# Value projection: two of three split products side by side, second half added by VectorE

### What does this kernel compute?

```python
x = x + 0.5 * ffn(layernorm(x))          # ffn: relu^2 up/down, plus a routed expert product, own layer norm
h = layernorm(x)                         # x is (1, 2048, 256)
Q, K, V = h @ Wq.T, h @ Wk.T, h @ Wv.T   # 16 heads of 16
x = x + softmax(causal(Q @ K.T / 4)) @ V @ Wo.T
x = x + 0.5 * ffn(layernorm(x))
```

### Which lines change?

The two halves of the value weights lie side by side in one tile. For each of the two blocks of 128 input columns one product of the high rows with both halves fills all 512 columns of the bank, and a second adds the low rows times the high weights to the first 256. ScalarE copies the first half as before; VectorE then adds the bank's second half to V, and that addition is what now gives the bank back. Its place in the list is that of the value tile.

```diff
-        wp = [[at(f"wp{m}{k}", 118.0625 + 4 * m + 2 * k, [P, KC, D], F32R) for k in range(2)] for m in range(3)]
+        wp = [[at(f"wp{m}{k}", 118.0625 + 4 * m + 2 * k, [P, KC, D], F32R) for k in range(2)] for m in range(2)]
+        wv = at("wv", 126.0625, [P, 2, KC, D], F32R)
+        wp.append([wv[:, 0], wv[:, 1]])
...
-                    nc.scalar.copy(V[:, t, :, 0:DH], ps[:, bank_of(event), 0:D].rearrange("p (h d) -> p h d", h=H)).then_inc(v_done, 1)
+                    nc.scalar.copy(V[:, t, :, 0:DH], ps[:, bank_of(event), 0:D].rearrange("p (h d) -> p h d", h=H)).then_inc(v_copied, 1)
...
+                elif kind == "v":
+                    c, j = what
+                    t = TC * c + j
+                    v_.wait_ge(v_copied, t + 1)
+                    nc.vector.tensor_tensor(V[:, t, :, 0:DH], ps[:, bank_of(event), D:2 * D].rearrange("p (h d) -> p h d", h=H), V[:, t, :, 0:DH],
+                                            ALU.add).then_inc(v_done, 1)
...
-                    product(ps[:, bank_of(event), 0:D], lambda a, k: xt[a][:, k, P * j:P * j + P], lambda b, k: wp[2][b][:, k, :],
-                            range(KC)).then_inc(vj_done, 1)
+                    halves = ps[:, bank_of(event), :].rearrange("p (a n) -> p a n", a=2)
+                    for k in range(KC):
+                        nc.tensor.matmul(halves, xt[0][:, k, P * j:P * j + P], wv[:, :, k, :], start=(k == 0), stop=False, skip_group_check=True)
+                        mm = nc.tensor.matmul(halves[:, 0], xt[1][:, k, P * j:P * j + P], wv[:, 0, k, :], start=False, stop=(k == KC - 1),
+                                              skip_group_check=True)
+                    mm.then_inc(vj_done, 1)
```

More of the change, by code:

```diff
@@ L491, in build @@
         pj_done, part_h, rest_done, part_m, part_l = (sem(n) for n in ("pj_done", "part_h", "rest_done", "part_m", "part_l"))
-        vj_done, v_done = sem("vj_done"), sem("v_done")
+        vj_done, v_copied, v_done = sem("vj_done"), sem("v_copied"), sem("v_done")
         parts_stored = sem("parts_stored")
```

### What does the profiler show before the change?

One profiled execution on the slowest core, in us unless ns is written; L12 is line 12 of the kernel. 1 busy time (PEld: TensorE's weight loads), 2 busy tenths in 40 slices (PEclk: granted clock), 3 DMA queues, 4 the chain that ended last, 5 costly groups with the idle time before them and its releaser, 6 DMA issues.

```text
span 279.1 us, 6017 instructions; the slowest of 8 cores (276.1 to 279.1 us)
## 1 busy us (share of the span) xinstructions
PE 259.3 (93%) x2292; PEld 199.7 (72%) x2292; DVE 178.2 (64%) x514; ACT 131.7 (47%) x295; POOL 43.2 (15%) x110
## 2 busy tenths in 40 slices
PE   7999999999989999999799989899999999879893
PEld 7988887879876788866488868675556454447782
DVE  0445579534767566887458996448977889952223
ACT  2377145962325762216751045564557554347520
POOL 5001200016000052000044531031111101120100
PEclk9999999999999999999999999999999999999998
DMA  5999111398860227700019820439200000000001
GB/s 119 349 215 190 71 33 46 93 195 193 133 113 1 75 71 145 127 0 2 0 29 205 153 40 2 115 115 186 43 4 2 2 2 2 0 4 4 2 0 38
DMA packets 15820, 21.76 MB, mean 78 GB/s; under 512 B 3056, under 2 KB 14064, under 8 KB 15408
## 3 DMA queue, kind: packets, MB, share of 16 engines
q1 hardware_dynamic: 15792, 21.38, 35.0%
HBM read 15.48 MB, written 3.80 MB: 69 GB/s over the span
## 4 chain that ended last, share of the span: by engine, by line
PE 66%; DVE 13%; SPq 6%; issue 5%; DMA 5%; ACT 4%; POOL 0%; DVEq 0%; ACTq 0%; POOLq 0%
PE ps L1176 23%; PE ps L1250 18%; PE ps L1364 7%; PE ps L1318 6%; DMA mask<-in_need_row 5%; PE ps L1348 5%; DVE ps L982 3%; PE ps L1308 2%; PE ps L1168 1%; SPq L616 1%; PE ps L1344 1%; DVE stat L1043 1%; DVE y L1041 1%; DVE yh L1049 1%; ACT relu L823 1%
## 5 line engine op out<-in xcount | busy, mean ns | idle before, releaser
L1250 PE MATMUL ps<-wd,hT 128*128 128x256 f32 x256 | 58.1, 380 | 0.0
L1176 PE MATMUL ps<-xT,wall 128*128 128x512 f32 x192 | 51.8, 415 | 0.7 <-DVE mxp L982 0.6
L1250 PEld LDWEIGHTS ps<-wd,hT 128*128 128x128 f32 x256 | 48.0, 190 | 6.2
L982 DVE CUSTOM_DVE_ANT_0 ps<-ps,mask 128x512 f32<-128x512 f32 x64 | 43.5, 702 | 2.8 <-PE ps L1318 2.6
L1176 PEld LDWEIGHTS ps<-xT,wall 128*128 128x128 f32 x192 | 35.9, 189 | 8.6 <-DVE mxp L982 0.9
L895 ACT ACTIVATE pr<-ps 128x512 f32<-128x512 f32 (+3 forms) x64 | 28.2, 498 | 19.9 <-PE ps L1348 19.6
L1318 PE MATMUL ps<-K,Q 128*128 128x512 bf16 (+1 forms) x64 | 24.7, 388 | 2.6 <-DVE mxp L982 0.9
L1348 PE MATMUL ps<-Q,K 128*128 128x128 bf16 (+6 forms) x384 | 26.2, 206 | 0.0
L1086 DVE TENSOR_REDUCE mxp<-ps 128x1 f32<-128x512 f32 x32 | 21.6, 689 | 6.8 <-PE ps L1318 6.3
L1176 PE MATMUL ps<-wall,xT 128*128 128x264 f32 (+1 forms) x132 | 24.7, 324 | 0.8 <-ACT moe L833 0.5
L1348 PEld LDWEIGHTS ps<-Q,K 128*128 128x128 bf16 x384 | 22.0, 98 | 4.4
(11 more groups left out here) (124 smaller groups left out, 379.1 us busy)
## 6 DMA issues: line engine op xcount, KB each, us to landing
k_parts_d<-parts SPq DMA_DIRECT2D x8, 384.0 KB, 3.1
K<-k_parts_d SPq DMA_DIRECT2D x4, 768.0 KB, 9.0
raw_x<-in_xT SPq DMA_DIRECT2D x8, 256.0 KB, 6.4
K<-ones SPq DMA_DIRECT2D x4, 512.0 KB, 5.9
K<-k_parts_d SPq DMA_DIRECT2D x4, 512.0 KB, 11.6
raw_u<-in_up_w SPq DMA_DIRECT2D x4, 256.0 KB, 6.4
wd<-in_down_w SPq DMA_DIRECT2D x1, 1024.0 KB, 8.6
x<-in_x SPq DMA_DIRECT2D x2, 512.0 KB, 8.0
```

Of the source, the lines that this page charges most:

```text
L982: return nc.vector.tensor_tensor_reduce(scores, scores, mask[:, first:first + w], 1.0, LOWEST, ALU.add, ALU.max, dst)
L1176: mm = nc.tensor.matmul(dst, lhs(a, k), rhs(b, k), start=(n == 0), stop=(n == 3 * len(chunks) - 1))
L1250: mm = nc.tensor.matmul(ps[:, bank_of(ring), 0:D], hid[:, i, P * j:P * j + P], wd[:, i, :], start=(i == 0), stop=(i == IC - 1))
```

### How fast was the old version?

| what | value |
|---|---|
| median of 3 runs | 282.33 us (281.05 to 282.56) |
| profiled execution | 280.86 us, span 279.1 us |
| TensorE (PE) busy | 259.3 us, 93% |
| weight load (PEld) busy | 199.7 us, 72% |
| VectorE (DVE) busy | 178.2 us, 64% |
| ScalarE (ACT) busy | 131.7 us, 47% |
| chain that ended last | PE 66%, DVE 13%, SPq 6%, issue 5%, DMA 5%, ACT 4% |

### What did the forecast say?

TensorE was taken to set the pace where the change acts (busy 93% of the span, VectorE 64%). Terms -1.8 + 1.8 + 2.4 + 0.3 = +2.7 us, added to 282.3, gave 285.0 us, between 282.8 and 287.0.

### Did it help?

The kernel now needs 2.2% more time.

The changed kernel took 287.44 us (median of 4 runs, 286.58 to 289.66) against 281.69 us for the kernel before (median of 4). The ratio is 1.0216, with a 95% interval of 1.0147 to 1.0286: about 5.75 us slower. This ratio and those of the experiments leave slow runs out (cores slowed as a group, or over 1.5% above the fastest run of the same kernel), and each is taken against the kernel before as it ran beside. The forecast had been 285.0 us, between 282.8 and 287.0. The direction came true; the loss was twice the forecast one.

A forecast was written before the change was run, and what follows sets the result against it.

The forecast's parts named there:

- The large halt in the score stage: Score stage: the fourth tile's addition delays the last chunk's normalization, so TensorE waits about 2.4 us at the transposes.
- The chunks: First two chunks: longer bank waits at the third tile and a late down product cost 0.9 us each, 1.8 us together.
- The gain of the products: Value tiles: two 512-wide and two 256-wide products replace six 256-wide, saving 0.11 us a tile, 1.8 us over sixteen.
- The small terms: Later additions on VectorE, after the score-stage halt: they have slack and cost perhaps 0.3 us.
- The way to the other side: Score-stage halt only replaces halts behind it, chunk waits hide, half the product gain stays: 281.5 us; chance of faster 0.06.

### Why the prediction had the direction right and the size wrong

**Main cause.** The change made the kernel 5.75 us slower (287.44 against 281.69 us), where 2.7 us had been forecast, because VectorE's new additions stand in its in-order list ahead of work that TensorE waits for, and because they, and no longer ScalarE's copies, now give the banks back. With the additions left out the kernel stood at 1.0012 of the time before (0.9977 to 1.0047), where the change stood at 1.0216. With one addition moved behind the last chunk's normalization, and two free banks given to the third and fourth value tile of the first two chunks, all sixteen additions kept, it stood at 0.9965 (0.9929 to 1.0001). So their place and their banks cost the time, and not their number.

**The large halt in the score stage: right.** It was forecast that the last chunk's normalization would wait for ScalarE's copy and the addition of the tile ahead of it, and that TensorE would stand about 2.4 us at the transposes. The weight load waited 2.54 us and the products 2.21. The normalization came 2.78 us later on all cores, of which 0.36 came back behind it on the cores whose clock held: 2.4 us net. Moving that single addition took 1.65 us of the 2.78 back. Ahead of the normalization at 175.46 us VectorE did nothing but wait 1.23 us for the copy and add. The Trainium skill, Perfetto Trace Analysis, "Tensor Engine Instruction (MATMUL, LD_WEIGHTS)", calls VectorE's and ScalarE's queues strictly first in, first out; the trace agrees.

**The chunks: this step failed, by its price.** Each of the first two chunks had been given 0.9 us for bank waits and a late down product. TensorE's weight loads waited 4.5 us there in two chunks against 0.5 before, so 2.0 us a chunk; with the gain of the products the chunks' stretches grew by 1.69 and 1.56 us, where some 0.5 had been forecast net. The value tiles waited 0.84 and 0.21 us in chunk 0. The larger part is the third tile's bank. Its addition had been put right behind VectorE's aggregation, and the end of that a microsecond later than before: 64.37 + 1.0 + 0.42 = 65.8 us, where the copy had given the bank back at 65.0, so 0.8 us late. It came 1.8 us late: the down product's weight load began 5.72 us behind the chunk's first value product instead of 3.92. Two terms were missed. The aggregation came 1.4 us later and not 1.0 (4.24 us behind the first value product instead of 2.85), as the second addition also waited 0.43 us for its own copy. And behind the aggregation (65.74 us) stand ScalarE's eps_z (66.15) and its copy (66.35) before VectorE can add (66.74), so that the down product, which waited 1.30 us, came at 67.22. With banks of their own for two of the four tiles the chunks took 2.29 and 2.06 us less, though the additions came no sooner behind the aggregation. That ScalarE's eps_z holds the copy back is read from the timelines; no run moved it.

**The gain of the products: sized wrongly, and mostly not to be had.** It had been put at 0.11 us for each of sixteen tiles, 1.8 us, from busy time over count: 155 ns for a 256-wide product. That quotient isn't the pace: six products that stand alone are busy for 0.96 us, as the last one overlaps with no next. In a train, this line of the kernel before, twelve weight loads of two tiles on core 3, gives the pace:

```profile
60.92 1.61 PEld L1176 LDWEIGHTS ps<-wp,xT 128*128 128x128 f32 x12
```

(1.61 - 0.19) / 11 is 0.129 us each, 0.77 us a tile. The new form takes 0.69 us in a train (61.50 to 62.19), so it gains 0.08 us. Between scores it gains nothing: 0.90 us in either form for the same tile. And where it gains, in the chunks, the banks were the limit: without the additions the waits for banks grew from 0.5 to 1.2 us, and the chunks were shorter by only 0.12 and 0.02 us. Only with banks of their own did the chunks come to 0.50 to 0.60 us under those of before. The Trainium skill, TensorE: Matmul & The Clock Gate, "Back-to-back issue gap", gives a spacing of N/2.4 + 2.5 ns for isolated single products at full clock. An estimate from it is 109 ns at 256 and 216 at 512, so one 512-wide product costs what two 256-wide ones do. In the trains here a 512-wide product took 220 to 230 ns and a 256-wide one 120 to 129, more than the estimate, and the new form was 0.08 us a tile better; between scores the trace agrees that the forms cost the same.

**The clock: not foreseen.** On four of eight cores the granted clock fell to 0.5 at the 2.2 us halt, and the stretch to the first sums took 5.9 to 6.8 us instead of 5.2. As the time is that of the slowest core, this adds up to 1.6 us to it. With the halt filled by ten products nobody reads, all eight cores took 5.2 us. That run's time, 1.0149 (1.0071 to 1.0226), isn't parted from the change's 1.0216, so what the clock costs the whole kernel stays open.

**The small terms.** The 0.3 us for later additions wasn't there: the next stretch took 11.26 us, and 11.30 before. In its place 0.37 us came back between chunk 0 and chunk 1's normalization, where cores of the kernel before took 18.7 to 19.7 us and those of the kernel after 18.7. With banks of their own, and so with chunk 0 as short as before, it went back to 19.07 us. The trace doesn't name what they waited for there: on the slowest core of the kernel before, the weight load of the first score product stood 1.26 us with no releaser shown.

**The sum in the forecast's terms.** The products gave 0.6 us and not 1.8 (0.08 in each of eight tiles, nothing in the other eight), the waits in the chunks cost 4.0 and not 1.8, the score stage 2.8 with the clock and not 2.4, the later additions nothing and not 0.3, and 0.4 us came back unforeseen: +5.8 us, and 5.75 measured. The largest part of the miss, 2.2 us, is the chunks' waits, and 1.2 us is the products' gain.

**The way to the other side** (the halt in the score stage only replaces halts behind it, and the product gain shows, 281.5 us) did not occur: the wait of 0.8 us for the turned rows' low parts is in both traces.

### What carries over to other kernels?

Before a step is handed to an engine with time to spare, look in that engine's list at what stands right behind it, and when its input comes: two additions of 0.42 us held the last chunk's normalization back by 2.8 us, as each waited for a copy while the normalization stood ready, and the second alone was worth 1.65 us. Follow bank releases over every engine that the new release passes, and give the banks out anew where some are free. Price a product by the distance between starts in a train, not by busy time over count, and count a gain only where the next wait isn't for a bank.

### What did the runs show of the hardware?

A halt of TensorE of 2.2 us brought a granted clock of 0.5 (1.2 GHz) for about 3 us on four of eight cores, in the changed kernel and again, on four cores, when the third and fourth value tile of the first chunks had banks of their own and this halt was the same. The fall came between the last 0.6 us of the halt and 1.5 us behind it. In the two runs with one addition moved behind the normalization the weight loads waited 0.9 us there and no core showed it, nor did any where products filled the halt. The Trainium skill, TensorE: Matmul & The Clock Gate, "What's actually happening", describes a gate between the full and the half rate that follows how busy the array has been; the trace agrees in both levels. Why the same halt cost some cores the clock and others not, no run here shows.

A shorter halt was followed by the same. Near the end TensorE stands 1.38 us for ScalarE's copy of the sums, in the kernel before too, and there the granted clock fell behind it on two of eight cores; in the changed kernel it did so on two others than the four above, without the additions on four, and with those banks alone on none. No run filled this halt. Windows of core 1 of the kernel before, the halt and, from 1.2 us behind it, the low clock (columns as in the windows of the result):

```profile
245.02:246.40 1.38, 0.00 (x1) 0.03 (x2) 0.04 (x1) 1.30 (x5) 1.15 (x5) 1.00 0.00 0
247.60:251.00 3.40, 3.15 (x53) 2.20 (x52) 1.54 (x5) 1.28 (x4) 0.00 (x0) 0.51 0.01 2
```
